# Another order of the projection groups, and one head-output scaling behind the exponential, in a transformer block with 16 heads

**Profile.** The page is one execution under the profiler, slowest core; times in us unless marked ns, Lnnn a source line. Parts: engine busy times, 40 slices in busy tenths (PEclk is TensorE's granted clock), DMA queues, the critical chain, the costliest instruction groups (busy, mean ns, idle before and its releaser), DMA issues. The chain is left out here.

```text
span 904.6 us, 13984 instructions
## 1 busy us (share of the span) xinstructions
PE 875.5 (97%) x4138; PEld 720.0 (80%) x4138; DVE 769.9 (85%) x1025; ACT 690.3 (76%) x1661; POOL 542.2 (60%) x460
## 2 busy tenths in 40 slices
PE   5999999999999999999999999999999999979998
PEld 5778888888888888787888888888888777758887
DVE  5899898888888988888898889888988999988555
ACT  3788888888888888888888888888788788623332
POOL 2566765766576657575757575756676575842222
PEclk9999999999999999999999999999999999999999
DMA  9010001000100010000100010001000000000001
GB/s 290 7 54 6 1 0 36 13 1 1 35 12 0 1 34 13 0 0 1 46 0 0 1 46 0 0 2 46 0 0 0 1 1 1 1 1 7 21 21 47
DMA packets 18568, 16.99 MB, mean 19 GB/s; under 512 B 3536, under 2 KB 17744, under 8 KB 18512
## 3 DMA queue, kind: packets, MB, share of 16 engines
q1 hardware_dynamic: 18512, 16.40, 5.9%
HBM read 14.30 MB, written 2.10 MB: 18 GB/s over the span
## 5 line engine op out<-in xcount | busy, mean ns | idle before, releaser
L777 PE MATMUL score<-qk 128*128 128x512 f32 x1536 | 402.2, 397 | 5.2 <-POOL qk L403 2.8
L1097 DVE TENSOR_REDUCE nmax<-score 128x1 f32<-128x1024 f32 x256 | 311.6, 1217 | 81.4 <-PE score L777 78.6
L777 PEld LDWEIGHTS score<-qk 128*128 128x128 f32 x1536 | 280.0, 188 | 68.9 <-ACT prob L635 7.8
L635 ACT ACTIVATE prob<-score,nmax 128x1024 f32<-128x1024 f32 x256 | 283.8, 1109 | 44.6 <-DVE nmax L1097 44.0
L1108 DVE SCALAR_TENSOR_TENSOR psumw<-prob,rz,psumw 128x1024 f32<-128x1024 f32 x224 | 314.6, 1405 | 0.2
L403 POOL TENSOR_TENSOR qk<-praw,qk 128x512 fp32r<-128x512 f32 x124 | 195.4, 1576 | 190.5 <-ACT qk L536 190.5
L415 POOL TENSOR_TENSOR attn<-attn,ysc 128x256 f32<-128x256 f32 x248 | 242.8, 982 | 63.2 <-ACT ysc L563 53.4
L533 ACT ACTIVATE praw<-proj 128x512 f32<-128x512 f32 x126 | 75.6, 600 | 63.7 <-PE proj L746 61.9
L563 ACT ACTIVATE ysc<-ybank,colsum 128x256 f32<-128x256 f32 x242 | 100.5, 469 | 14.0 <-POOL attn L415 7.9
L792 PE MATMUL ybank<-mvoh,hTh 128*128 128x512 f32 x248 | 97.7, 394 | 4.8 <-DVE attn L1183 3.2
L746 PE MATMUL proj<-hTh,wqkh 128*128 128x512 f32 x252 | 99.5, 395 | 0.2 <-ACT praw L533 0.2
(11 more groups left out here) (167 smaller groups left out, 1081.3 us busy)
## 6 DMA issues: line engine op xcount, KB each, us to landing
wraw<-in_L_attn_w_qkv SPq DMA_DIRECT2D x24, 256.0 KB, 3.0
x<-in_L_attn_x SPq DMA_DIRECT2D x4, 512.0 KB, 7.1
woraw<-in_L_attn_w_o SPq DMA_DIRECT2D x8, 256.0 KB, 2.7
out<-attn SPq DMA_DIRECT2D x16, 128.0 KB, 1.7
prob<-in_L_wmod SPq DMA_DIRECT2D x2, 512.0 KB, 6.1
wdraw<-in_L_ffn_wq_down SPq DMA_DIRECT2D x1, 704.0 KB, 4.6
attn<-in_L_ffn_wq_gate SPq DMA_DIRECT2D x1, 640.0 KB, 8.7
attn<-in_L_ffn_wq_up SPq DMA_DIRECT2D x1, 640.0 KB, 6.0
```

Of the source, the lines that this page charges most:

```text
L635: nc.scalar.activation(prob[:, t % 4, :], score[t % 2][:, :, :], ACT.Exp, bias=nmax[:, t % 4:t % 4 + 1], scale=1.0, accum_out=zsum[:, t % ...
L777: last = nc.tensor.matmul(score[buf][:, h, :], st[:, tile], mov[:, h * BANK:(h + 1) * BANK], start=n == 0, stop=n == 2)
L1097: nc.vector.tensor_reduce(nmax[:, t % 4:t % 4 + 1], score[t % 2][:, :, :], AX.XY, ALU.max, negate=True).then_inc(max_done, 1)
```

**Timings so far.**

- time, median of 3 runs: 906.68 us (905.8 to 907.42)
- profiled execution: 906.47 us, span 904.6 us
- TensorE busy: 875.5 us (97%)
- VectorE busy: 769.9 us (85%)
- ScalarE busy: 690.3 us (76%)
- GpSimd busy: 542.2 us (60%)

**Computes.**

```python
# x: (2, 1024, 256) float32; w_qkv: (256, 3 * 16 * 128); w_o: (16 * 128, 256)
mod = (silu(c) @ wmod).reshape(2, 6, 1, -1)
sa, ca, ga, sb, cb, gb = (mod[:, i] for i in range(6))
# ga and gb are then kept at least 0.25 away from zero
h = layernorm(x) * (1 + ca) + sa
q, k, v = heads(h @ w_qkv)                      # 16 heads of 128
probs = softmax(q @ k.T / sqrt(128), axis=-1)
values = einsum('bhqk,bhkd->bhkd', probs, v)    # column sums of probs, times v
x = x + ga * (values @ w_o)
h = layernorm(x) * (1 + cb) + sb
x = x + gb * ffn(h)                             # gated, hidden size 704, quantised weights
```

**Change tried.** The projection groups of a unit are computed in the order queries 0, keys 0, keys 1, queries 1. The raw buffer is now chosen by the place in the order. The scores of a unit begin when three groups are split; the fourth, the queries of the last four tiles, is waited for at the unit's fifth step (`qt == TB`, TB is 4). The first unit, projected ahead of the steps, keeps its order and its wait. At step 20 of a pair (`BEHIND`), except in the last pair, ScalarE scales the head-output tile due there behind the step's projection eviction and exponential and not ahead of them.

```diff
+        ORDER = (0, 2, 3, 1)
+        BEHIND = YSUM[1] + 1
...
-            def proj_split(n, par, g):
+            def proj_split(n, par, at):
-                w, blk = g // 2, g % 2
+                w, blk = ORDER[at] // 2, ORDER[at] % 2
                 cols = slice(blk * BANK, (blk + 1) * BANK)
                 pool.wait_ge(proj_hi, n + 1)
-                nc.gpsimd.tensor_tensor(qk[:, par, 2 * w + 1, cols], praw[:, g % 2, :],
+                nc.gpsimd.tensor_tensor(qk[:, par, 2 * w + 1, cols], praw[:, at % 2, :],
                                         f32(qk[:, par, 2 * w, cols]), ALU.subtract).then_inc(proj_lo, 1)
...
+            def scale_tiles(p, t, first, last):
+                if t == 0 and not first:
+                    y_scale(y_count(p, 0) - 1, QT - 1, 0, None)
+                for phase, tile in y_scales(t, last):
+                    if not (first and phase == 0):
+                        y_scale(y_count(p, phase) + tile, tile, 1 - phase,
+                                sums_count(p, 1 if phase else -1, 0))
...
-                    if t == 0 and not first:
-                        y_scale(y_count(p, 0) - 1, QT - 1, 0, None)
-                    for phase, tile in y_scales(t, last):
-                        if not (first and phase == 0):
-                            y_scale(y_count(p, phase) + tile, tile, 1 - phase,
-                                    sums_count(p, 1 if phase else -1, 0))
+                    if last or t != BEHIND:
+                        scale_tiles(p, t, first, last)
...
-                        proj_out(p * (4 * UNITS) + 4 * ahead + g, ahead % 2, g)
+                        proj_out(p * (4 * UNITS) + 4 * ahead + at, ahead % 2, at, ORDER[at])
...
                     nc.scalar.activation(prob[:, t % 4, :], score[t % 2][:, :, :], ACT.Exp, ...)
+                    if not last and t == BEHIND:
+                        scale_tiles(p, t, first, last)
...
                         else:
-                            pe.wait_ge(proj_lo, p * (4 * UNITS) + 4 * j)
+                            pe.wait_ge(proj_lo, p * (4 * UNITS) + 4 * j - 1)
+                    if qt == TB and not (first and j == 0):
+                        pe.wait_ge(proj_lo, p * (4 * UNITS) + 4 * j)
...
-                        run_proj(p * (4 * UNITS) + 4 * ahead + g, ahead % UNITS, g, half)
+                        run_proj(p * (4 * UNITS) + 4 * ahead + at, ahead % UNITS, ORDER[at], half)
```

More of the change, by code:

```diff
@@ L451, in pair @@
                 for t in range(STEPS):
-                    ahead, g, half = proj_at(t)
+                    ahead, at, half = proj_at(t)
                     if half and not (last and ahead >= UNITS):
-                        proj_split(p * (4 * UNITS) + 4 * ahead + g, ahead % 2, g)
+                        proj_split(p * (4 * UNITS) + 4 * ahead + at, ahead % 2, at)
                     if first and FFN_OF.get(t - 1, FFN_Y) < FFN_Y:
@@ L522, in hT_block, with proj_out @@
                 last.then_inc(hT_hi, 1)
-            def proj_out(n, par, g, bank=proj):
+            def proj_out(n, par, at, g, bank=proj):
                 w, blk = g // 2, g % 2
@@ L532, in proj_out @@
                     act.wait_ge(first_lo, n - 1)
-                nc.scalar.activation(praw[:, g % 2, :], bank[:, :], ACT.Copy, scale=1.0 if w else SCALE)\
+                nc.scalar.activation(praw[:, at % 2, :], bank[:, :], ACT.Copy, scale=1.0 if w else SCALE)\
                   .then_inc(proj_read, 1)
                 act.wait_ge(proj_read, n + 1)
-                nc.scalar.activation(qk[:, par, 2 * w, blk * BANK:(blk + 1) * BANK], praw[:, g % 2, :],
+                nc.scalar.activation(qk[:, par, 2 * w, blk * BANK:(blk + 1) * BANK], praw[:, at % 2, :],
                                      ACT.Copy).then_inc(proj_hi, 1)
@@ L547, in _ @@
             for g in range(4):
-                proj_out(g, 0, g, (proj, misc)[g % 2])
+                proj_out(g, 0, g, g, (proj, misc)[g % 2])
             hT_blocks(0, 2)
@@ L886, in pair @@
                     if not (last and ahead >= UNITS):
-                        if ahead >= UNITS and g == half == 0:
+                        if ahead >= UNITS and at == half == 0:
                             pe.wait_ge(wqk_lo, p * 2 + 3 + (ahead - UNITS))
-                        if first and ahead == 2 and g == half == 0:
+                        if first and ahead == 2 and at == half == 0:
                             pe.wait_ge(hT_lo, NB * DC)
-                        run_proj(p * (4 * UNITS) + 4 * ahead + g, ahead % UNITS, g, half)
+                        run_proj(p * (4 * UNITS) + 4 * ahead + at, ahead % UNITS, ORDER[at], half)
                     phase, ms = y_matmuls(t, last)
```

**Outcome.** New time over old: 0.9956, so close to no change.

The changed kernel took 902.24 us (median of 6 runs, 900.83 to 903.59) against 906.45 us before (6 runs beside it, 905.8 to 907.42). The ratio is 0.9956, with a 95% interval of 0.9945 to 0.9967: 0.44% faster, some 4.2 us.

A forecast was written before the change was run, and what follows sets the result against it. TensorE was taken to set the pace, so only its standstill could be won. Terms of 4.2 and 0.7 us gave about 4.9 us, taken as 4.4 us: 902.3 us, range 900.3 to 905.3.

The forecast's parts named there:

- two terms: Time won at the scores' waits for GpSimd's split, about 4.2 us, and from the moved scaling, about 0.7 us.
- TensorE sets the pace: Where the change acts, TensorE is busy 104.78 of 105 us from 560 us on; only its standstill can be won.
- that term: Scores' nine waits for GpSimd's low-part split vanish: 2.8 us visible plus nine times 0.16 us hidden, about 4.2 us.
- The score steps after it do not take it back: After the vanished split wait, ScalarE's evictions mostly wait for TensorE themselves, so the whole chain moves forward; 4.2 us kept.
- The moved scaling: Scaling put behind the exponential lets the projection bank's eviction start earlier; worth about 0.7 us to matmuls.
- the five waits for the projection's eviction: Weight loads' waits, 1.6 us, laid to the scaling's 0.85 us ahead of the eviction; they should go.
- the waits for an exponential would stay: Weight loads' wait for the exponential of the step before, 7.8 us, stays: that exponential ran ahead of the moved scaling.

**Why the prediction was right, and where its terms were not.**

The time was foretold as 902.3 us, in a range of 900.3 to 905.3, and measured as 902.24 us. The way it was won is the one that was foretold. That the figure was met so closely is luck: of its two terms one was empty, the other was too small by 1.2 us, and 1.7 us were given back at places that the forecast did not look at.

**The main cause is that TensorE no longer stands still at the beginning of a unit for GpSimd's last split, the subtraction that gives the low part of a projection group.** The forecast said that TensorE sets the pace and that these waits were the time to win. That was right for the six pairs of heads in the middle, and in the first and the last it held in part. With the new order and the moved scaling kept, but the scores again waiting for all four groups, the kernel took 907.01 us (ratio to the kernel before 1.0003, 0.9994 to 1.0011). With the new order and the relaxed wait alone it took 902.77 us (ratio 0.9955, 0.9940 to 0.9969). The waits of the scores for GpSimd, 2.8 us in 9 times, are gone from the profile.

**The size of that term.** It was put at 4.2 us: the 2.8 us shown, and 9 times 0.16 us which the modelled ends of the matmuls hide. The starts of the steps in the two traces give 5.4 us: 0.48 to 0.50 us in each of pairs 2 to 7 and 0.91 us in the first, all at the third unit of the pair, and 1.10 and 0.45 us at the third and the fourth unit of the last. The forecast left out that a standstill costs at the second matmul too. After the wait the first score matmul is followed by the next in 0.33 us where the pace is 0.23 us, and six scores took 1.65 us behind a wait and 1.52 us without one: 0.12 to 0.14 us more at the third unit of each pair, and 0.05 us at the fourth unit of the last.

**"The score steps after it do not take it back" failed in the first and the last pair.** In the first pair 1.37 us were given back, in the last 0.32 us. In the first pair a split of GpSimd now began 0.12 us ahead of VectorE's accumulation of the probabilities, and the accumulation took 2.26 us where it had taken 1.27 us. TensorE then stood 0.99 us longer ahead of the transposes for the column sums. With that split and the next one held back until the accumulations were done, both took 1.27 us, that standstill vanished, and the kernel took 900.73 us. With the first alone held back, the overlap moved on to the next accumulation (1.99 us) and the kernel took 902.87 us. The forecast had looked for give-back in TensorE's waits for exponentials and in ScalarE, not in two engines that hold each other up.

The other 0.36 us of the first pair stayed in every one of these kernels. The step that failed there is the first of the forecast, that TensorE sets the pace: it was read from 105 us in the middle of the kernel, where VectorE is busy for 91.58 us. From 35 us to 140 us it is busy for 95.48 us, and in the five steps concerned it never stood still for more than 0.04 us. TensorE came 0.91 us earlier there, VectorE's maxima only 0.56 us, and the exponentials and TensorE followed VectorE. The last pair's 0.32 us look alike in the trace (an accumulation that now began inside an addition of GpSimd took 1.56 us and not 1.27, with no idle time of VectorE behind it until two maxima later), but no run tested it.

**The moved scaling is worth nothing that can be seen, where 0.7 us were expected.** With it alone the kernel took 906.67 us (ratio 0.9996, 0.9988 to 1.0005), which would not tell 0.7 us from nothing, but in pairs 2 to 7 the steps around the moved scaling (20 to 22, counted from 0, of a pair's 32) have the same length within 0.05 us in this kernel and in the changed one as in the kernel before. The step that failed is a wrong address: the five waits for the projection's eviction (1.6 us of weight loads before) were given to step 20, because the eviction there ended just before the bank was wanted. They are at steps 3 and 9 of the first pair and at step 1 of three others. At step 20 the eviction ended in time, and the weight load that wanted the bank began 0.05 us behind the one before it. Four waits for the eviction (1.2 us) are still in the profile after the change. That the waits for an exponential would stay, the forecast had right: 7.8 us of weight loads before, 8.1 us after.

**Why the last split was late at one unit of four.** The forecast took the waits as they stood. In the kernel before, the last split for the third unit began 0.28 us behind an accumulation of VectorE in pairs 2 to 7 and took 2.15 us, where splits that met none took 1.3 us. In the last pair it took 1.27 us, but the additions of GpSimd in front of it met the accumulation and took 2.48 us, against 1.57 us with the accumulation moved. Moved out of the way, the accumulation left the split at 1.30 us and the standstill vanished with the old order and the old wait; but VectorE, late by one accumulation, then held up the exponentials, and the kernel took 911.13 us (ratio 1.0045, 1.0033 to 1.0057). So the overlap is what made the split late, and a wait placed later is the cheaper cure of the two. What made the fourth unit of the last pair late (0.45 us) was not followed up.

**What to carry to other kernels.**

Before a wait is priced, look at which step each of its occurrences belongs to; a total in the list of waits does not say where it is, and a transfer or eviction that ends "just before" it is wanted costs nothing. When an engine is asked for its result earlier or later, ask which of its neighbours it then meets: here a gain of about 1 us was given back because a split began 0.12 us ahead of an accumulation and not 0.2 us behind it. Which engine sets the pace is to be read for each stretch in which the change acts: one stretch from the middle did not speak for the first pair. A need for data in parts (three groups now, the fourth at the step that reads it) removes a wait without touching the engine that is late.

**What the runs showed of the hardware.**

**VectorE's accumulation and GpSimd's subtraction or addition hold each other up, and the second pays.** Both read two operands from SBUF. In the kernel before, 31 splits of GpSimd with no accumulation in their time took 1.3 us (median); 75 that began during one ended 1.14 to 1.16 us after it, whether they had begun 0.05 us or 0.96 us behind its start. The other way, 93 accumulations that began during an addition or subtraction of GpSimd ended 1.08 us (median) after it had ended; 29 that met none took 1.27 us. So the second does nearly all of its work after the first has ended. The one that starts first is not slowed: in one kernel, with GpSimd ahead by 3 ns, VectorE took 2.38 us and GpSimd 1.30, in another, with VectorE ahead by 10 ns, 1.28 us and 2.41. A fill of a buffer by GpSimd did not hold VectorE up: an accumulation begun at 81.14 us, inside the fill below, took 1.27 us.

```profile
79.91 3.53 POOL L468 MEMSET attn<- 128x4096 f32 x1
```

The Trainium skill, page "SBUF — State Buffer", section "SBUF: two separate sides", says of the port pair that the two engines share that it is "an exclusive lock, not a bandwidth split", held by who starts first for its whole instruction, and that a VectorE operation with two SBUF inputs meets it only against a GpSimd operation that reads SBUF. These traces agree on each of the three: the one that came first kept its 1.3 us, the second ended 1.08 to 1.16 us behind it (0.15 to 0.2 us less than one instruction takes alone), and the fill, which reads nothing, was not in the way.

**A standstill of TensorE costs at the second matmul as well.** In all 31 places of the traces before and after where a step's first score matmul began behind a visible standstill, the second started 0.33 to 0.34 us after the first, in place of 0.23 us. So a wait shown as 0.20 us cost 0.48 us of time: 0.36 us ahead of the first matmul and 0.12 us in the step behind it.
